# Two stages of a decoder in one block, with a projection moved ahead of the second scores

## What was changed

The two stages stand in one block. `quantised_linear` becomes `quantised_then_normed`, and `normed_attention` opens no block; it declares its buffers in that of the other and gives back one program for each engine, which are put into the other's programs. Its scores, turned exponentials and values use the banks `yo` and `tr` of the quantised stage, which keeps four `yo` banks instead of five, so that the fifth product of a group waits for the first sum.

Steps -3 and -2 (`early`) stand ahead of the last group on TensorE and ScalarE, behind the sums of the last group but one on VectorE, and ahead of the last two norms on GpSimd. Steps from -1 on (`rest`) come behind all of the quantised stage, on TensorE behind its last sum. The setup of the second stage is at the start on GpSimd, behind the first two loads on SP, and ahead of the last quantisation on VectorE. On SP the rows of batches 0 and 1 are loaded behind the store of group 2; the loads from batch 2 on stand behind the stores of groups 3 and 4. A load of a batch waits for the stores of its rows (`arrived`).

In each step `project_kq` stands ahead of the scores of part 1 instead of behind the values of that turn.

The diff, without changes of indentation and blank lines:

```diff
@@ -1057,7 +1059,19 @@
-def quantised_linear(nc, x, W, bias, out):
+@dataclass
+class Programs:
+    sync: Callable
+    gpsimd: Callable
+    tensor: Callable
+    scalar: Callable
+    vector: Callable
+    early: Callable
+    rest: Callable
+def quantised_then_normed(nc, x, W, bias, mid, *normed):
@@ -1065,6 +1079,7 @@
     BLOCK = 32
     T = 5
+    YO = 4
     GROUPS = TILES // T
     PAIRS = GROUPS // 2
     W_COLS, X_COLS = KD * D, T * D
@@ -1099,7 +1114,7 @@
         nbias = a.sb("nbias", [P, 2, T])
         xn = a.sb("xn", [P, 2, T, D])
         tr = [a.psum(f"tr{n}") for n in range(2)]
-        yo = [a.psum(f"yo{n}") for n in range(T)]
+        yo = [a.psum(f"yo{n}") for n in range(YO)]
         turns = a.sem("turns")
         w_in = a.sem("w_in")
@@ -1125,18 +1140,23 @@
         xn_done = Event(a, "xn_done", T, T)
         x_g = x.rearrange("(g p t) d -> g p (t d)", p=P, t=T)
-        out_g = out.rearrange("(g p t) d -> g p (t d)", p=P, t=T)
+        out_g = mid.rearrange("(g p t) d -> g p (t d)", p=P, t=T)
         def cut(ap, t):
             return ap[:, t * D:(t + 1) * D]
-        def passes(eng, body):
-            for m in range(0, PAIRS):
-                body(m, 0)
-                body(m, 1)
-            body(PAIRS, 0)
+        def passes(body, first, last):
+            for n in range(first, last):
+                body(n // 2, n % 2)
+        def arrived(sp, n):
+            g = (S * n + S - 1) // (P * T)
+            if n == 0 or g != (S * n - 1) // (P * T):
+                sp.wait_ge(*stored[g % 2].at(g // 2 + 1, 0))
+        na = normed_attention(nc, ctx, yo, tr[0], tr[1], arrived, mid, *normed)
         block = ctx.enter_context(nc.Block())
         @block.sync
@@ -1159,21 +1179,24 @@
             load(0, 0)
             load(0, 1)
+            first, others = na.sync(sp)
             for m in range(1, PAIRS):
                 for u in range(2):
                     load(m, u)
                     store(m - 1, u)
             load(PAIRS, 0)
-            for n in range(GROUPS - 3, GROUPS):
-                store(n // 2, n % 2)
-            for u in range(2):
-                sp.wait_ge(*stored[u].at((GROUPS + 1 - u) // 2, 0))
+            store(PAIRS - 1, 0)
+            first()
+            store(PAIRS - 1, 1)
+            store(PAIRS, 0)
+            others()
         @block.gpsimd
         def _(pool):
             open_all(pool, xb_done, xd_done, xn_done)
             identity(pool, ident, setup, 0)
             pool.memset(half[:, :], -0.5).then_inc(setup, 1)
+            sequence = na.gpsimd(pool)
             pool.wait_ge(setup, 3)
             pool.wait_ge(w_in, 32)
@@ -1217,10 +1240,16 @@
                 norm(*((m, 0) if u else (m - 1, 1)))
             group(0, 0)
-            for m in range(0, PAIRS):
+            for m in range(0, PAIRS - 1):
                 group(m, 1)
                 group(m + 1, 0)
+            group(PAIRS - 1, 1)
+            times_scale(PAIRS, 0)
+            add_bias(PAIRS, 0)
+            na.early(sequence, -3)
+            norm(PAIRS - 1, 1)
             norm(PAIRS, 0)
+            na.rest(sequence)
         @block.tensor
         def _(pe):
@@ -1247,8 +1276,10 @@
                 pe.wait_ge(*xT_done.at(n, t + 1))
                 if t == 0:
                     pe.wait_ge(*z_done.at(n, 0))
+                if t >= YO:
+                    pe.wait_ge(*z_done.at(n, t - YO + 1))
                 for k in range(KD):
-                    mm = pe.matmul(yo[t][:, 0:D], xT[:, t % 2, k * P:(k + 1) * P], wT[:, k, :], start=(k == 0), stop=(k == KD - 1))
+                    mm = pe.matmul(yo[t % YO][:, 0:D], xT[:, t % 2, k * P:(k + 1) * P], wT[:, k, :], start=(k == 0), stop=(k == KD - 1))
                 mm.then_inc(yo_done.sem, 1)
             def group(m, u):
@@ -1258,7 +1289,12 @@
                     if t:
                         product(m, u, t - 1)
-            passes(pe, group)
+            passes(group, 0, GROUPS - 1)
+            sequence = na.tensor(pe)
+            na.early(sequence, -3)
+            group(PAIRS, 0)
+            pe.wait_ge(*z_done.at(GROUPS - 1, T))
+            na.rest(sequence)
         @block.scalar
         def _(act):
@@ -1276,7 +1312,11 @@
                     act.wait_ge(*yo_done.at(n, t - 1))
                     act.activation(xT[:, t % 2, :], tr[t % 2][:, 0:D], ACT.Copy).then_inc(xT_done.sem, 1)
-            passes(act, group)
+            passes(group, 0, GROUPS - 1)
+            sequence = na.scalar(act)
+            na.early(sequence, -3)
+            group(PAIRS, 0)
+            na.rest(sequence)
         @block.vector
         def _(dve):
@@ -1327,7 +1367,7 @@
                 dve.wait_ge(*xn_done.at(n, -T))
                 for t in range(T):
                     dve.wait_ge(*yo_done.at(n, t + 1))
-                    dve.tensor_tensor(z[:, u, t, :], yo[t][:, 0:D], cut(xb[:, u, :], t), ALU.add).then_inc(z_done.sem, 1)
+                    dve.tensor_tensor(z[:, u, t, :], yo[t % YO][:, 0:D], cut(xb[:, u, :], t), ALU.add).then_inc(z_done.sem, 1)
                 dve.wait_ge(*z_done.at(n, T))
                 for t in range(T):
                     ins = dve.bn_stats(stats[:, u, t, :], z[:, u, t, :])
@@ -1338,15 +1378,22 @@
                 ins.then_inc(mv_done.sem, 1)
             quantise_x(0, 0)
-            for m in range(0, PAIRS):
+            for m in range(0, PAIRS - 1):
                 quantise_x(m, 1)
                 output(m, 0)
                 quantise_x(m + 1, 0)
                 output(m, 1)
+            quantise_x(PAIRS - 1, 1)
+            output(PAIRS - 1, 0)
+            sequence = na.vector(dve)
+            quantise_x(PAIRS, 0)
+            output(PAIRS - 1, 1)
+            na.early(sequence, -3)
             output(PAIRS, 0)
+            na.rest(sequence)
-def normed_attention(nc, x, parity, causal, WkqT, WvT, WuT, ln, out):
+def normed_attention(nc, ctx, sc, tr, ov, arrived, x, parity, causal, WkqT, WvT, WuT, ln, out):
@@ -1354,7 +1401,6 @@
     HC = P // HD
     HH = 2 * H
     DEN = 256
-    with ExitStack() as ctx:
         a = Place(nc, ctx, "na")
         wkq = a.sb("wkq", [P, KD, 2 * D])
         wsum = a.sb("wsum", [P, KD * HH])
@@ -1392,9 +1438,6 @@
         xn = a.sb("xn", [S, 2, D])
         mix = a.psum("mix")
         kq = a.psum("kq")
-        sc = [a.psum(f"sc{j}") for j in range(4)]
-        tr = a.psum("tr")
-        ov = a.psum("ov")
         turns = a.sem("turns")
         w_in = a.sem("w_in")
@@ -1444,19 +1487,15 @@
         def lag(m, u, r, steps):
             return (*shift(m, u, (r - steps) // 4), (r - steps) % 4)
-        def passes(eng, body):
-            for n in range(-3, 2):
-                body(n // 2, n % 2)
-            for m in range(1, B // 2 - 2):
-                body(m, 0)
-                body(m, 1)
-            for n in range(B - 4, B + 2):
+    def early(body, first):
+        for n in range(first, -1):
                 body(n // 2, n % 2)
-        block = ctx.enter_context(nc.Block())
+    def rest(body):
+        for n in range(-1, B + 2):
+            body(n // 2, n % 2)
-        @block.sync
-        def _(sp):
+    def on_sync(sp):
             open_all(sp, *xq_in, *xr_in, *stored)
             sp.dma_start(wkq[:, :, :], WkqT.rearrange("(k p) n -> p k n", p=P)).then_inc(w_in, 16)
             sp.dma_start(lns[:, :], ln).then_inc(w_in, 16)
@@ -1468,6 +1507,7 @@
             def load(m, u):
                 n = 2 * m + u
                 sp.wait_ge(*xt_done.at(n, -1))
+            arrived(sp, n)
                 sp.dma_start(xq[:, u, :], x_s[n]).then_inc(xq_in[u].sem, 16)
             def load_residual(m, u):
@@ -1488,18 +1528,19 @@
                 if there(m, u, 0):
                     load_residual(m, u)
-            for n in range(-5, 4):
+        def first():
+            for n in range(-5, -3):
                 body(n // 2, n % 2)
-            for m in range(2, B // 2 - 3):
-                body(m, 0)
-                body(m, 1)
-            for n in range(B - 6, B + 3):
+        def others():
+            for n in range(-3, B + 3):
                 body(n // 2, n % 2)
             for u in range(2):
                 sp.wait_ge(*stored[u].at(B // 2, 0))
-        @block.gpsimd
-        def _(pool):
+        return first, others
+    def on_gpsimd(pool):
             open_all(pool, rs_done, xn_done)
             identity(pool, ident, setup, 0)
             pool.memset(half[:, :], -0.5).then_inc(setup, 1)
@@ -1532,10 +1573,9 @@
                 if there(m, u, -2):
                     norm(*shift(m, u, -2))
-            passes(pool, sequence)
+        return sequence
-        @block.tensor
-        def _(pe):
+    def on_tensor(pe):
             open_all(pe, xt_done, kq_done, kqT_done, pv_done, sc_done, tr_done, ov_done, yo_done)
             pe.wait_ge(w_in, 16 * LOADS)
             pe.wait_ge(setup, 7)
@@ -1630,6 +1670,8 @@
             def sequence(m, u):
                 for r in range(4):
+                if r == 0 and there(m, u, 2):
```

(79 more changed lines are left out.)

660 lines of the change are left out of this document (304 added, 356 removed).

## What the kernel has to compute

```python
# feed-forward part of layer 0: quantised linear
xq, xs = _mx_quantize(x2)      # blocks of 32, scale = max|x| / 7.5, nearest of an FP6 grid
wq, ws = _mx_quantize(w2)
out = (xq * xs[..., None]).reshape(x2.shape) @ (wq * ws[..., None]).reshape(w2.shape).T + bias
# self attention of layer 1: keys and queries normed by head, 16 heads of 16
k = _ln((x @ Wk.T).reshape(b, t, h, s), kln_w, kln_b)
q = _ln((x @ Wq.T).reshape(b, t, h, s), qln_w, qln_b)
v = (x @ Wv.T).reshape(b, t, h, s)
dot = jnp.where(causal, -jnp.inf, jnp.einsum('bqhs,bkhs->bhqk', q, k) * scalefactor)
out = jnp.einsum('bhqk,bkhs->bqhs', softmax(dot), v).reshape(b, t, e) @ Wu.T
# x = _layernorm(x + out) after each
```

## Baseline

| | us |
|---|---|
| median of 3 runs (lowest, highest) | 3374.68 (3372.26, 3380.63) |
| profiled execution | 3382.45 |
| its span, first to last instruction | 3380.8 |
| quantised linear, first load to last row normed | 1247.5 to 1358.5 |
| normed attention, first instruction to last row normed | 1362.5 to 1776.7 |
| mean granted TensorE clock | 0.909 |

### Profiler output for the unedited kernel

One profiled execution on the slowest core, in us unless ns is written; L12 is line 12 of the kernel. 1 busy time (PEld: TensorE's weight loads), 2 busy tenths in 40 slices (PEclk: granted clock), 3 DMA queues, 4 the chain that ended last, 5 costly groups with the idle time before them and its releaser, 6 DMA issues. The chain is left out here.

```text
span 3380.8 us, 70834 instructions
## 1 busy us (share of the span) xinstructions
PE 2905.4 (86%) x23441; PEld 1873.0 (55%) x23441; DVE 2273.4 (67%) x10028; ACT 1988.4 (59%) x5876; POOL 1520.7 (45%) x2394
## 2 busy tenths in 40 slices
PE   8999998799999964699985888888888888789997
PEld 4555564476767643355552444454444445456897
DVE  2454545377777768366665999999999999722232
ACT  3333332377777741477763899898998988831111
POOL 0122222366666547467652444445444454405454
PEclk9999998799999986699986889889898988789999
DMA  2000000111111101101001000000000000063796
GB/s 76 14 23 15 18 13 15 59 44 47 45 47 45 47 30 53 37 27 31 27 24 44 17 23 20 23 18 20 23 20 22 19 20 22 5 236 151 267 355 218
DMA packets 105958, 190.85 MB, mean 56 GB/s; under 512 B 11779, under 2 KB 86794, under 8 KB 100334
## 3 DMA queue, kind: packets, MB, share of 16 engines
q1 hardware_dynamic: 101262, 176.34, 15.7%
q0 software_dynamic: 4320, 9.86, 0.8%
HBM read 145.22 MB, written 42.90 MB: 56 GB/s over the span
## 5 line engine op out<-in xcount | busy, mean ns | idle before, releaser
L3100 DVE MAX8 sa_cand<-sa_s 128x8 f32<-128x45 f32 (+3 forms) x3328 | 399.7, 190 | 31.2 <-ACT sa_s L2946 31.2
L914 ACT ACTIVATE ca_p<-ca_sm,ca_nb 100x361 f32<-100x361 f32 x512 | 301.0, 589 | 173.9 <-DVE ca_nb L995 173.5
L729 POOL TENSOR_SCALAR ca_p<-ca_p,ca_rec 100x361 f32<-100x361 f32 x512 | 281.8, 571 | 250.4 <-DVE ca_rec L1009 250.3
L2703 POOL TENSOR_SCALAR sa_s<-sa_s,sa_unit,sa_nu 128x361 f32<-128x361 f32 (+1 forms) x416 | 261.4, 645 | 204.0 <-DVE sa_nu L3192 204.0
L523 DVE RECIPROCAL ta_rec<-ta_den 128x400 f32<-128x400 f32 x64 | 169.6, 2650 | 247.3 <-PE ta_den L384 247.3
L2827 PE MATMUL sa_tr<-sa_ident,sa_s 128*128 128x128 f32 (+3 forms) x1248 | 230.7, 304 | 115.8 <-ACT sa_pT L2980 100.4
L995 DVE CUSTOM_DVE_ANT_0 ca_sm<-ca_sc,ca_mb 100x361 f32<-100x361 f32 x512 | 250.0, 526 | 59.2 <-PE ca_sc L816 57.7
L2962 ACT ACTIVATE sa_spare_a<-sa_s,sa_nu 128x361 bf16<-128x361 f32 (+1 forms) x416 | 247.3, 595 | 56.1 <-DVE sa_nu L3194 56.0
L2693 POOL TENSOR_TENSOR sa_over<-sa_cand,sa_tc 128x280 f32<-128x280 f32 (+3 forms) x128 | 99.4, 777 | 401.2 <-DVE sa_tc L3119 263.6
L288 POOL TENSOR_SCALAR_AFFINE_SELECT ta_pT<-ta_pT 100x400 f32<-100x400 f32 x128 | 66.5, 543 | 453.8 <-ACT ta_pT L466 453.8
L2827 PEld LDWEIGHTS sa_tr<-sa_ident,sa_s 128*128 128x128 f32 (+3 forms) x1248 | 163.2, 159 | 186.1 <-ACT sa_pT L2980 129.1
(11 more groups left out here) (313 smaller groups left out, 7187.5 us busy)
## 6 DMA issues: line engine op xcount, KB each, us to landing
me_we<-m_experts SPq DMA_DIRECT2D x40, 1024.0 KB, 7.4
me_wd<-m_experts SPq DMA_DIRECT2D x40, 512.0 KB
ca_cTs<-cT SPq DMA_DIRECT2D x32, 361.0 KB
sa_cTs<-cT SPq DMA_DIRECT2D x32, 361.0 KB
rows_acc<-me_zeros SPq DMA_DIRECT2D x1, 7196.0 KB
rows_in<-me_zeros SPq DMA_DIRECT2D x1, 7168.0 KB
ea_near<-rows_acc SPq DMA_DIRECT2D x40, 128.5 KB, 5.4
mo_xe<-rows_in SPq DMA_DIRECT2D x40, 128.0 KB
```

What stands on the lines that cost most here:

```text
L729: ins = pool.tensor_scalar(p[:, r, j, :], p[:, r, j, :], rec[:, r, j:j + 1], 1.0, ALU.mult, ALU.mult)
L914: act.activation(p[:, r, j, :], sm[:, r % 2, j, :], ACT.Exp, bias=nb[:, r % 2, j:j + 1], scale=-1.0, accum_out=den[:, r, j:j + 1]).then_in ...
L2703: pool.tensor_scalar(s[0:rows, u, i, :], s[0:rows, u, i, :], unit[0:rows, :], nu2[0:rows, i:i + 1], ALU.mult, ALU.add).then_inc(p_done.sem, 1)
L3100: ins = dve.max(cand[0:rows, i, q, :], s[0:rows, u, i, PART[q]:PART[q + 1]])
```

## Measured

Change in run time: -1.2%.

The changed kernel took 3337.85 us (median, 3335.04 to 3342.78) beside 3377.65 us of the kernel before in the same runs: a ratio of 0.9884, with a 95% interval of 0.9863 to 0.9906, 39.8 us less. Forecast were 3334 us and 41.2 us less, from a median of 3374.68 for the kernel before, which came out 3.0 us higher here. The changed kernel's profiled execution has a span of 3340.7 us and a mean granted clock of 0.916.

The account below looks back on a forecast made before the run. Every stage stands behind a barrier, so savings pass on whole; a seam with little busy and a step loop with a misplaced wait bound it. Seam 13.9 plus steps 27.3 gave 41.2 us off 3374.7: 3334, range 3318 to 3356.

Parts of the forecast that it names:

- The steps: Attention-stage loop, projection moved ahead of the second scores: 10.59 us a step for 11.05; 27.3 us over 27 steps, clock included.
- The clock: TensorE's clock over 27 attention steps: the 14.9 us above 298.4 are low clock and taken as regained.
- The falls: Drops of TensorE's granted clock in the attention steps, where nine of 27 projections took over 2.7 us; taken as gone.
- the long stretch without a large product: TensorE from value projection to projection, 4.9 us of transposes, small products and waiting; no stretch over 2.7 in the new order.
- The rival that the falls would stay: Attention steps: the clock still falls because waits of 0.27 and some 0.2 us remain; steps give 12.4 us, 3348; chance 0.18.
- its first rival: Falls stay, shorter waits bring no clock back: sum 26.3 us, 3348 (also put at 3349); chance 0.18.
- The seam: From the quantised stage's end to the attention stage's start: second scores at 1375.8 against 1389.68, giving 13.9 us.
- the walk: Seam times reckoned event by event on the clock of before, from the last quantisation's end at 1343.7 to second scores at 1375.8.
- the mis-sized term: Quantised stage with four product banks: the fifth product's stall, taken as 0.3 us a group, between 0 and 0.6.
- a sign of being wrong: Prediction wrong if batch 0's root on GpSimd stands later than 1360 or the third transpose later than 1375.
- The last steps: End of the attention stage, steps without a projection: claimed to stay as they were.
- The first two full steps: The two steps before the 27, from 1389.68 to 1418.82, mostly at low clock: left unchanged, 6 us either way.

Follow-up runs that it names:

- the bank: Changed kernel with the fifth product of groups 0 to 3 in the attention stage's keys-and-queries bank, waiting for no sum: 3335.22 us, ratio 0.9875 to the kernel before.
- the loads alone: Changed kernel with loads of batches 2 and 3 issued on SP ahead of the stores of groups 3 and 4: 3334.15 us, ratio 0.9874 to the kernel before.
- the kernel with the filled wait: Kernel before, order and blocks unchanged, with six constant transposes on TensorE ahead of the second scores from batch 2 on: 3363.64 us beside 3374.15.
- the order alone: Kernel before with only the projection moved ahead of the second scores, both stages in their own blocks: 3347.53 us, ratio 0.9914.
- the seam alone: Changed kernel with the projection back behind the values of its turn, only the stages joined: 3363.73 us, ratio 0.9957 to the kernel before.

## Looking back

### Why the prediction was right, point by point

*The steps.* 10.59 us were forecast and 10.60 came, by the chain of links that was named: the third scores behind the maxima, the copy on VectorE, ScalarE's copy of the turned rows in front of the projection. The wait there was put at 0.27 and is 0.28. That this copy closes the loop was shown by moving it: with it ahead of the fourth exponentials the steps are 10.29, while with the bank or the loads alone, the edits beside it, they stay at 10.60.

*The clock.* The falls were taken as gone and were. The 27 steps took 286.6 us between second scores; 285.9 were forecast. The reason given was incomplete: the long stretch without a large product is there in the kernel with the filled wait too, and its clock holds. So the forecast rested in part on a theory that fell, and that it came true all the same was to that extent luck. The prediction also measured the two stretches unalike, 4.9 us from start to start before and 2.7 from an end to the next start in the new order; from end to start it is 3.8 before. And in one of the nine slow projections (1569.10, 3.59 us) the clock had not fallen just ahead: the granted clock was 1.00 in the 1.1 us before it and 0.60 in the first us of it. What the new order removed is a wait amid small work; either half of that was enough. The rival that the falls would stay because waits remain is ruled out for waits of up to 0.80 us in the new place.

The Trainium skill (TensorE: Matmul & The Clock Gate, "Why this matters for your kernels") ties drops of the clock to idle gaps far longer than 0.78 us. The kernel before and the one with the wait filled don't agree that only those count: they differ in six transposes put into 0.78 us of waiting, and the granted clock over their steps is 0.95 and 1.00.

Without the clock's share the prediction's sum is 3374.7 - 26.3 = 3348 us, as its first rival has it, and not 3349.

*The seam* gave 10.2 us instead of 13.9. The mechanism was the forecast one (third transpose behind SP's last store, that behind GpSimd's root and two norms, TensorE idle). On the clock of before, which is 2.2 us less than that of the rows above, the walk came out so:

| | forecast | measured |
|---|---|---|
| end of the last quantisation | 1343.7 | 1344.7 |
| first transpose | 1345.2 | 1347.8 |
| root of batch 0 done | 1357.8 | 1360.4 |
| last norm done | 1367.7 | 1370.7 |
| third transpose | 1371.0 | 1374.8 |
| second scores | 1375.8 | 1379.5 |

Most of the delay, 2.6 us, is there at the first transpose, and the mis-sized term is the fifth product: "I take 0.3" us a group, within 0.6. The sums and the restart of the quantisation behind them took 5.24 us for 3.91 (1288.62 to 1293.86, and before 1286.35 to 1290.26), so 1.3 a group. I had reckoned with at most a tile's 1.66 us behind the first sum of 0.35, but at low clock the product alone took over 2 us (issued at 1347.42, 0.56 behind the start of the first sum, and 2.05 long). Ahead of the last quantisation three such waits cost 4.0 us instead of 0.9. VectorE made up a part: the wait of 1.88 us for its rows that it had before is gone,

```profile
1309.29 1.49 DVE L1292 TENSOR_REDUCE ql_amax<-ql_xs 128x40 f32<-128x1280 f32 x1 [1.88 <-DMA ql_xs<-rows]
```

the centring took 2.9 us for 3.2, and the last quantisation, with GpSimd idle for 9.98 us of it, 12.5 for 13.2. Behind the first transpose the two norms took 0.5 us more than forecast, and the way from the last of them to the third transpose 0.8 more. The bank's own experiment gives 3.3 us back, but 0.9 to 1.2 of these the sum had already counted, so the fifth product is some 2 us of the missing 3.7. The root, done at 1360.4, and the third transpose, at 1374.8, came out at the very edge of what was named as a sign of being wrong (1360 and 1375).

*What was overlooked.* The loads of batches 0 and 1 wait for a count that TensorE opens when it comes to the second stage's program (`open_all` at the start of `on_tensor`), which is behind group 3's fifth product: ready to go at 1337.4, they went at 1347.52. In the kernel with the bank of its own, where nothing holds that product, they went at 1337.15, right behind the store issued at 1336.73. It cost at most the 0.48 us for which TensorE waited at 1349.94, since TensorE was held by that product anyway.

*The end.* The last steps were left at nothing. They ran 5.1 us faster, measured from the second scores of batch 29 until the last row is normed. The windows of that stretch, before, in the changed kernel and with the wait filled:

```profile
1730.62:1776.66 46.04, 37.10 (x432) 23.04 (x432) 25.96 (x121) 20.94 (x66) 18.44 (x33) 0.71 0.07 20
...
1694.43:1735.38 40.95, 31.27 (x429) 20.52 (x428) 25.80 (x121) 20.03 (x63) 17.05 (x31) 0.83 0.08 22
...
1715.84:1756.90 41.06, 33.01 (x444) 21.10 (x444) 25.83 (x121) 20.96 (x66) 18.49 (x33) 0.88 0.08 22
```

Of this, 1.8 us are the order: before, the projection of batch 31 still stands behind the second scores of batch 29, and now it is ahead of them, so that from there to the second scores of batch 30 it is 9.21 us for 11.04, in every kernel with the moved projection. The other 3.3 us go with the granted clock, 0.83 for 0.71. The third window has the old order and 0.88, and is as short as the second; the order alone had 0.92 there and 37.8 us. In the steps that have no projection the wait ahead of the second scores is back, and the changed kernel's clock falls just behind it:

```profile
1703.64 0.43 PE L1626 MATMUL ql_yo<-na_kz,na_qT 32*100 32x100 f32 x8 [0.78 <-DVE na_nb L1792]
```

The first two full steps gave 1.5 us, within the 6 left for them.

*The parts together.* In the profiles, order alone saves 34.3 us in the block and the seam alone 22.0, together 42.9: 13.5 us are missing. Of these, 6.6 lie between the second scores of batch 0 and those of batch 2, where the granted clock was 0.59 before, 0.68 with the order alone, 0.79 with the seam alone and only 0.64 in the changed kernel, and 5.0 at the end of the stage, with 0.71, 0.92, 0.80 and 0.83. Some of that differs between executions: the changed kernel's two profiles are 1.6 us apart in the first stretch and 1.1 in the second. In the medians of the runs it is 30.8 and 14.6 beside 39.8, so 5.6 us are missing.

### What to carry to other kernels

A large product that waits for nothing should stand ahead of the wait, not behind it. What a wait on TensorE costs is not only its length: in one place 0.78 us cost 14.8 us in 27 steps through the clock though it was off the loop, so fill it or put large work next to it. A wait that was off the loop can also come back where a step has less work, as here at the end of the stage. When two stages are joined, look at what stands in front of each queue's first new instruction: here SP's loads behind stores, GpSimd's root behind norms and a product behind its bank held the next stage, and changing these three took 12.7 us out of the seam (at the projection of batch 2) where joining the stages and moving the projection had given 10.2.

### What the runs showed of the hardware that I had not expected

The granted clock of TensorE can fall to its lower level with no gap longer than 0.78 us and TensorE busy for 10.07 of 11.05 us; six idle-time transposes of 0.12 us each kept it at 1.00 over 287 us. GpSimd's five norms of a group took 8.20 us beside VectorE's quantisation in the kernel before and 3.57 us where they fell beside the end of the centring, one reduction and small instructions, 2.70 us beside little work; the same VectorE instruction (128x1280, the last of the quantisation) took 1.73 us in the one case and 1.49 in the other.
